# A click-through model on one core: the fourth and the last group share the PSUM banks, and one set of layers over 512 columns ends the kernel

## The diff under test

The fourth group (tiles 12 and 13) takes columns 0 to 255 of the two `ps_h0` banks and tiles 0 to 1 of `field_rows` and `pair_rows`, the last group columns 256 to 511 and tiles 2 to 3 (`PLACED`, `COLUMNS`). The layers of the fourth group no longer run during the last one. Instead one set of layers over 512 columns follows at the end, with the scores written by two activations of 256 columns. Waits of the last group's copies and loads on the fourth group's sums become waits on the third's (`OVER`), and its first sum doesn't wait for a hidden0. TensorE adds chunks 3 and 4 and the dense part ahead of chunk 5 without the wait on `multiplied`; before, chunks 3 to 5 came behind that wait. ACT's copies of fields each wait for the unit four before; before, every second one waited for the unit three before. The parts left out of the diff put `PLACED[r]` and `OVER[r]` into the other copies and loads in the same way.

```diff
@@ -74,9 +74,16 @@
     END = PHASES - 1
     WIDTH = [n * P for n in ABREAST]
+    PLACED = [slice(0, n) for n in ABREAST[:-1]] + [slice(ABREAST[-2], ABREAST[-2] + ABREAST[-1])]
+    COLUMNS = [slice(0, w) for w in WIDTH[:-1]] + [slice(WIDTH[-2], WIDTH[-2] + WIDTH[-1])]
+    LAYERS = GROUPS - 1
+    LAST_LAYERS = LAYERS - 1
+    DEEP = [n * P for n in ABREAST[:-2]] + [BANK]
+    OVER = [r - 1 for r in range(GROUPS - 1)] + [GROUPS - 3]
     LAST_NS = len(STAGES[END])
-    HELD = 3
+    HELD = 4
+    FOURTH = END - 1
     CHUNK_5_BEFORE = 23
     POOL_24 = 13
     POOL_25 = 17
@@ -245,12 +252,12 @@
         def side_by_side(r, laid):
             if ABREAST[r] == K:
                 return laid.rearrange("p q t b -> p (q t b)")
-            return laid[:, :, 0:ABREAST[r], :].rearrange("p q t b -> p q (t b)")
+            return laid[:, :, PLACED[r], :].rearrange("p q t b -> p q (t b)")
         def across(r, bank):
             if ABREAST[r] == K:
                 return bank
-            return bank[:, 0:WIDTH[r]].rearrange("p (q x) -> p q x", q=QUADS)
+            return bank[:, COLUMNS[r]].rearrange("p (q x) -> p q x", q=QUADS)
         def products(p, s):
             tiles = tiles_of(p)
...
@@ -293,21 +300,21 @@
                                      rows_T[Q * q:Q * (q + 1), j, :, 0:n, :].rearrange("p u k b -> p u (k b)"))\
                             .then_inc(passed[j], DMA)
                     if r:
-                        sp.wait_ge(lz_summed, MOVED * (r - 1) + j + 1)
+                        sp.wait_ge(lz_summed, MOVED * OVER[r] + j + 1)
                     sp.wait_ge(passed[j], DMA * QUADS * (r + 1))
-                    sp.dma_start(field_rows[:, j, :, 0:n, :].rearrange("p q k b -> p q (k b)"),
+                    sp.dma_start(field_rows[:, j, :, PLACED[r], :].rearrange("p q k b -> p q (k b)"),
                                  passage[j, :, :, :, 0:n * Q].rearrange("u e q x -> (u e) q x")).then_inc(rows_in[j], DMA)
             r = END
             sp.wait_ge(rows_turned, CH * (r + 1))
-            sp.wait_ge(lp_summed, (TAIL + 1) * r)
+            sp.wait_ge(lp_summed, (TAIL + 1) * (OVER[r] + 1))
             for q in range(QUADS // 2):
...
@@ -455,18 +462,18 @@
-            def make_hidden0_half(r):
+            def make_hidden0_half():
                 dve.wait_ge(half_summed, HALVES)
-                dve.wait_ge(h1_summed, r)
-                nc.vector.tensor_scalar(hidden0[:, 1, 0:WIDTH[r]], ps_h0[:, 1, 0:WIDTH[r]], lb_col[:, 1:2], 0.0, ALU.add, ALU.max)\
+                dve.wait_ge(h1_summed, LAST_LAYERS)
+                nc.vector.tensor_scalar(hidden0[:, 1, :], ps_h0[:, 1, :], lb_col[:, 1:2], 0.0, ALU.add, ALU.max)\
                     .then_inc(half_made, 1)
             dve.wait_ge(raw_in, DMA)
...
@@ -529,8 +536,8 @@
                 first, end = UNITS[p][u]
                 here = UNITS_BEFORE[p] + u
-                n = here + 1 - COPIES
-                if n >= 0 and n % 2:
+                n = here - COPIES
+                if n >= 0:
                     before = next(q for q in range(PHASES) if n < UNITS_BEFORE[q + 1])
                     last = UNITS[before][n - UNITS_BEFORE[before]][1] - 1
...
@@ -555,9 +562,9 @@
                 if u == 0:
                     act.wait_ge(pairs_turned, NPM * r + m + 1)
                     if r:
-                        act.wait_ge(lp_summed, (TAIL + 1) * (r - 1) + end)
+                        act.wait_ge(lp_summed, (TAIL + 1) * OVER[r] + end)
                 for q in range(QUADS):
-                    ins = nc.scalar.copy(pair_rows[Q * u:Q * (u + 1), first:end, q, 0:ABREAST[r], :],
+                    ins = nc.scalar.copy(pair_rows[Q * u:Q * (u + 1), first:end, q, PLACED[r], :],
                                          pairs_T[Q * q:Q * (q + 1), first:end, 0:ABREAST[r], u, :])
                 if u == PLACES - 1:
                     ins.then_inc(pairs_laid, 1)
...
@@ -567,36 +574,40 @@
-            def make_hidden0(r):
-                if r == 0:
+            def make_hidden0(y):
+                if y == 0:
                     act.wait_ge(mlp_in, DMA * MLP_LOADS)
                 else:
-                    act.wait_ge(h1_summed, r)
-                if r < END:
-                    act.wait_ge(lp_summed, (TAIL + 1) * (r + 1))
+                    act.wait_ge(h1_summed, y)
+                if y < LAST_LAYERS:
+                    act.wait_ge(lp_summed, (TAIL + 1) * (y + 1))
                 else:
+                    act.wait_ge(lp_summed, (TAIL + 1) * (FOURTH + 1))
                     act.wait_ge(half_summed, 1)
-                for h in range(HALVES if r < END else 1):
-                    nc.scalar.activation(hidden0[:, h, 0:WIDTH[r]], ps_h0[:, h, 0:WIDTH[r]], ACT.Relu, bias=lb_col[:, h:h + 1])\
+                for h in range(HALVES if y < LAST_LAYERS else 1):
+                    nc.scalar.activation(hidden0[:, h, 0:DEEP[y]], ps_h0[:, h, 0:DEEP[y]], ACT.Relu, bias=lb_col[:, h:h + 1])\
                         .then_inc(hidden0_made, 1)
-            def make_hidden1(r):
-                act.wait_ge(h1_summed, r + 1)
-                if r:
-                    act.wait_ge(logit_made, r)
-                nc.scalar.activation(hidden1[:, 0:WIDTH[r]], ps_h1[:, 0:WIDTH[r]], ACT.Relu, bias=b1_col[:, 0:1])\
+            def make_hidden1(y):
+                act.wait_ge(h1_summed, y + 1)
+                if y:
+                    act.wait_ge(logit_made, y)
+                nc.scalar.activation(hidden1[:, 0:DEEP[y]], ps_h1[:, 0:DEEP[y]], ACT.Relu, bias=b1_col[:, 0:1])\
                     .then_inc(hidden1_made, 1)
-            def make_scores(r):
-                act.wait_ge(logit_made, r + 1)
-                places = scores[:, :].rearrange("o (q b t) -> o q t b", q=QUADS, t=TILES)\
-                    [:, :, FIRST_TILE[r]:FIRST_TILE[r] + ABREAST[r], :]
-                nc.scalar.activation(places, ps_end[0:1, 0:WIDTH[r]].rearrange("o (q t b) -> o q t b", q=QUADS, b=Q),
-                                     ACT.Sigmoid, bias=bf_one[:, 0:1]).then_inc(scored, 1)
+            def make_scores(y):
+                act.wait_ge(logit_made, y + 1)
+                for r in ([y] if y < LAST_LAYERS else [FOURTH, END]):
+                    places = scores[:, :].rearrange("o (q b t) -> o q t b", q=QUADS, t=TILES)\
+                        [:, :, FIRST_TILE[r]:FIRST_TILE[r] + ABREAST[r], :]
+                    ins = nc.scalar.activation(places,
+                                               ps_end[0:1, COLUMNS[r]].rearrange("o (q t b) -> o q t b", q=QUADS, b=Q),
+                                               ACT.Sigmoid, bias=bf_one[:, 0:1])
+                ins.then_inc(scored, 1)
             for p in range(ROUNDS):
                 for u, (first, end) in enumerate(UNITS[p]):
@@ -604,11 +615,11 @@
                     if p:
                         if first == 0:
                             lay_last_pairs(p - 1)
-                        if first == 8:
+                        if first == 8 and p < END:
                             make_hidden0(p - 1)
-                        if first == 12:
+                        if first == 12 and p < END:
                             make_hidden1(p - 1)
-                        if first == 14:
+                        if first == 14 and p < END:
                             make_scores(p - 1)
                     if p == END:
                         if first == 16:
@@ -625,9 +636,9 @@
                 if p < END:
                     lay_last_rows(p)
             lay_last_pairs(END)
-            make_hidden0(END)
-            make_hidden1(END)
-            make_scores(END)
+            make_hidden0(LAST_LAYERS)
+            make_hidden1(LAST_LAYERS)
+            make_scores(LAST_LAYERS)
         @block.tensor
         def _(pe):
@@ -643,7 +654,7 @@
             def sum_lz(r, j):
                 if r == 0 and j == 0:
                     pe.wait_ge(wz_in, DMA * 2)
-                if r and j == 0:
+                if 0 < r < END and j == 0:
                     pe.wait_ge(hidden0_made, HALVES * r)
                 pe.wait_ge(rows_in[j], DMA * (r + 1))
                 for h in range(HALVES):
@@ -685,45 +696,53 @@
                 nc.tensor.matmul(across(r, ps_h1[:, :]), w1_dense[:, :], dense_of(r),
                                  start=True, stop=False)
-            def sum_h1(r):
+            def sum_last_dense():
+                pe.wait_ge(hidden1_made, LAST_LAYERS)
+                group = FIRST_TILE[FOURTH] // K
+                nc.tensor.matmul(ps_h1[:, :].rearrange("p (g q x) -> p g q x", g=2, q=QUADS), w1_dense[:, :],
+                                 dense_T[:, group, :, :, :].rearrange("d q (g t) b -> d g q (t b)", g=2),
+                                 start=True, stop=False)
+
+            def sum_h1(y):
                 for h in range(HALVES):
-                    if r == END and h:
+                    if y == LAST_LAYERS and h:
                         pe.wait_ge(half_made, 1)
```

(63 more changed lines are left out.)

## What the kernel has to compute

```python
# BATCH 2048, 26 fields, embeddings of 32, 13 dense inputs, layers of 256, 128 and 1
embed = tables[arange(26)[None, :], sparse_inputs]      # (2048, 26, 32)
p   = einsum('bfe,bge->bfg', embed, embed)
l_z = einsum('bfe,feh->bh', embed, w_z)
l_p = einsum('bfg,fgh->bh', p, w_p)
l_1 = relu(concatenate([l_z + l_p + l_b, dense_inputs], axis=-1))
h   = relu(l_1 @ W1 + b1)
return sigmoid(h @ Wf + bf)
```

## The kernel as it stood

| | before |
|---|---|
| median of 3 runs (lowest to highest) | 543.98 us (542.72 to 544.92) |
| the profiled execution's own time | 545.13 us |
| its span | 543.3 us |
| busy PE / DVE / ACT / POOL | 155.2 / 421.8 / 82.3 / 403.1 us |
| PE matmuls by line: L650 / L666 / L694 / L702 / L685 | 82.6 / 45.1 / 12.7 / 6.8 / 7.7 us |
| gathers, L336 | 416, 945 ns each, 393.2 us; 125.5 us of issue time between them |
| granted TensorE clock, mean | 0.604 |
| chain that ended last | POOL 73% of the span, issue 24%, DMA 1%, PE 1% |

### One profiled run, no edit

The page is one execution under the profiler, slowest core; times in us unless marked ns, Lnnn a source line. Parts: engine busy times, 40 slices in busy tenths (PEclk is TensorE's granted clock), DMA queues, the critical chain, the costliest instruction groups (busy, mean ns, idle before and its releaser), DMA issues.

```text
span 543.3 us, 1798 instructions
## 1 busy us (share of the span) xinstructions
PE 155.2 (29%) x244; PEld 63.5 (12%) x244; DVE 421.8 (78%) x280; ACT 82.3 (15%) x221; POOL 403.1 (74%) x430
## 2 busy tenths in 40 slices
PE   0020202411234026122027004440221743165146
PEld 0000000100011002000002001110000222043022
DVE  4204099899993459999998309899999999987993
ACT  0000000000060011100025002100006310151334
POOL 6777777777777777777777777777777777777772
PEclk9995556556557557665556556855655855565556
DMA  6243435251214334324312443434222342233320
GB/s 149 21 53 21 43 29 45 43 53 14 52 12 50 37 29 53 52 18 48 51 13 17 47 52 25 41 53 31 34 52 14 36 60 41 32 39 46 41 32 13
DMA packets 44571, 21.63 MB, mean 40 GB/s; under 512 B 24448, under 2 KB 42253, under 8 KB 44557
## 3 DMA queue, kind: packets, MB, share of 16 engines
q0 software_dynamic: 13312, 6.84, 23.9%
q1 hardware_dynamic: 31246, 14.67, 10.3%
HBM read 15.14 MB, written 6.30 MB: 39 GB/s over the span
## 4 chain that ended last, share of the span: by engine, by line
POOL 73%; issue 24%; DMA 1%; PE 1%; ACT 0%; DVE 0%; POOLq 0%
POOL rows L336 72%; DMA rows<-in_L_rec_tables,which 1%; POOL rows L360 1%; POOL rows L352 0%; PE ps_h L666 0%; PE ps_h L694 0%; DMA raw<-in_r_sparse_inputs 0%; PE ps_end L702 0%; ACT pair_rows L570 0%; ACT scores L598 0%; ACT hidden L591 0%; DVE pairs_T L451 0%; DVE wrap L375 0%; DVE which L383 0%; DVE bounded L378 0%
## 5 line engine op out<-in xcount | busy, mean ns | idle before, releaser
L336 POOL DMA_INDIRECT rows<-in_L_rec_tables,which x416 | 393.2, 945 | 128.3 <-issue 125.5
L402 DVE TENSOR_TENSOR prod<-ps_copy,rows 128x128 f32<-128x128 f32 (+35 forms) x130 | 198.8, 1569 | 102.4 <-ACT ps_copy L539 102.1
L416 DVE TENSOR_REDUCE pairs<-prod 128x40 f32<-128x1280 f32 (+19 forms) x66 | 193.1, 2931 | 0.0
L650 PE MATMUL ps_h<-field_rows,wz 128*128 128x512 f32 (+1 forms) x120 | 82.6, 844 | 232.9 <-DMA field_rows<-passage 232.1
L539 ACT COPY ps_copy<-rows 128x256 f32<-128x256 f32 (+3 forms) x60 | 20.9, 348 | 377.0 <-DMA rows<-in_L_rec_tables,which 376.8
L650 PEld LDWEIGHTS ps_h<-field_rows,wz 128*128 128x128 f32 x120 | 33.6, 305 | 280.9 <-DMA field_rows<-passage 226.7
L666 PE MATMUL ps_h<-pair_rows,w_pair 96*128 96x512 f32 (+5 forms) x80 | 45.1, 735 | 64.7 <-ACT pair_rows L560 64.4
L560 ACT COPY pair_rows<-pairs_T 32x384 f32<-32x384 f32 (+2 forms) x84 | 31.2, 372 | 62.6 <-DVE pairs_T L447 61.7
L666 PEld LDWEIGHTS ps_h<-pair_rows,w_pair 96*128 96x128 f32 (+2 forms) x80 | 21.8, 284 | 89.9 <-ACT pair_rows L560 56.6
L694 PE MATMUL ps_h<-hidden,w 128*128 128x512 f32 (+1 forms) x20 | 12.7, 779 | 59.2 <-ACT hidden L584 59.2
L435 DVE STREAM_TRANSPOSE rows_T<-rows 128x512 f32<-128x512 f32 (+2 forms) x35 | 19.6, 561 | 0.0
(11 more groups left out here) (24 smaller groups left out, 22.8 us busy)
## 6 DMA issues: line engine op xcount, KB each, us to landing
rows<-in_L_rec_tables,which POOLq DMA_INDIRECT x416, 3.4
passage<-rows_T SPq DMA_DIRECT2D x72, 64.0 KB, 2.7
field_rows<-passage SPq DMA_DIRECT2D x18, 256.0 KB, 3.2
passage<-rows_T SPq DMA_DIRECT2D x48, 32.0 KB, 2.2
field_rows<-passage SPq DMA_DIRECT2D x12, 128.0 KB, 3.1
wz<-in_L_rec_w_z SPq DMA_DIRECT2D x1, 768.0 KB, 5.6
w_pair<-in_w_low SPq DMA_DIRECT2D x1, 288.0 KB, 5.4
w_back<-in_w_high SPq DMA_DIRECT2D x1, 288.0 KB, 5.7
```

Of the source, the lines that this page charges most:

```text
L336: nc.gpsimd.indirect_dma_start(rows_of(p)[:, f, k, :], None, table_rows, bass.IndirectOffsetOnAxis(ap=which[:, t, f:f + 1], axis=0),).then ...
L402: ins = nc.vector.tensor_tensor(products(p, s)[:, :, at:at + high - low, :], own.broadcast_to([P, tiles, high - low, E]), rows_of(p)[:, lo ...
L416: nc.vector.tensor_reduce(pairs[:, 0:tiles_of(p), first:end], products(p, s), AX.X, ALU.add).then_inc(summed, 1)
L650: ins = nc.tensor.matmul(across(r, ps_h0[:, h, :]), wz[:, j, h * P:(h + 1) * P], side_by_side(r, field_rows[:, j, :, :, :]), start=(j == 0 ...
```

## On the chip

Change in run time: +0.52%.

The changed kernel takes 547.23 us (median of 11 runs, 545.73 to 548.45); the kernel before, timed beside it, took 544.14 us (11 runs). The ratio is 1.0052 with a 95% interval of 1.0037 to 1.0067: slower, by 2.0 to 3.6 us. Timed a second time it was 546.70 against 544.35 us, ratio 1.0049 (1.0031 to 1.0068).

What follows compares the result with a forecast made beforehand. The end was taken as bound by a serial chain: gathers until 523 us, POOL's last pairs until 533.8 us, then successive waits down to the scores. Added terms of 3.65 us gave 543.98 + 3.65 = 547.6 us, between 545.8 and 549.0.

Steps and rivals of the forecast that it cites:

- The freed time in the middle is time that nobody waited for: Fourth group's layers on ACT and PE, during POOL's gathers: removing them, like the looser waits, shortens nothing on the chain.
- Plus 3.65 us in the tail: Behind the last pair sum: wider matmuls, logit, activations and a second scores activation together add 3.65 us.
- plus 1.8 us for the two matmuls of the layer: L694 at the end, 256 to 512 columns: about 0.9 us per 256 columns at clock 0.50, plus 1.8 us.
- 0.85 for the logit: L702 at the end: took 1.01 us for 256 columns, widening adds 0.85 us.
- hidden1: Activation at the end going from 0.47 to 0.68 us: plus 0.2 us.
- up to the first layer's matmul: Activation of hidden0 at the end: plus 0.15 us, of which a part hides behind the second half's sum.
- 0.65 for the scores: Scores at the end: two activations of 0.68 us instead of one, plus 0.65 us.
- Chunk 5 at the lower clock may cost up to 0.6 us: PE just before the end: full clock of 530 to 535 us may move, up to 0.6 us more for chunk 5.
- The strongest way to the other side: Layers at full clock, last rows landing a microsecond earlier: 545.2 us; chance of within 0.5% was 0.22.
- the 2.65 us that were added on PE: Two L694 matmuls and the logit at the end: 2.65 us added on PE, halved if at full clock.

## Looking back

### Why the prediction was right, and which term was too large

The prediction was 547.6 us, between 545.8 and 549.0, and slower by over 0.5% with a chance of 0.74. Measured were 547.23 us and a ratio of 1.0052 (1.0037 to 1.0067). The ratio lies just past half a per cent, and its interval reaches to both sides of it. The direction and the place of the cost were right. That the time came within 0.4 us of the forecast is in part luck: the forecast added 3.65 us behind the last pair sum, and the first trace after shows 1.87 there.

**The main cause.** The last group's layers stand behind the last pair sum, at the very end of the kernel, and the change makes them twice as wide. With the widening alone put into the kernel before, it took 1.0041 (1.0023 to 1.0059) of its time; the whole change took 1.0052 and, timed again, 1.0049. With all of the change but the widening, and the fourth group's layers left out, the kernel took 1.0014 (0.9999 to 1.0029).

**"The freed time in the middle is time that nobody waited for": right, as far as could be measured.** The last gather starts at 522.16 us after and 522.11 before, though PE was busy 1.2 us less over the whole span and ACT 0.8 us less. The gathers, one after another on POOL, pace the kernel up to there. The kernel without the widening leaves room for a cost of the rest of between 0 and 1.6 us; if there is one, no trace shows where.

**"Plus 3.65 us in the tail": the right places, but TensorE's part was too large.** The tail is the stretch from the last pair sum to the scores. The forecast took every added column at the lower clock: plus 1.8 us for the two matmuls of the layer (two records each in the trace) and 0.85 for the logit. The first trace after showed plus 0.99 and 0.01. The price at that clock was not too high: before, the two matmuls took 2.05 us, or about 1.02 for each 256 columns, where the forecast had put 0.9. What it had wrong is that the clock would stay low. The activations were nearer: 0.21 us for hidden1 as forecast, 0.21 up to the first layer's matmul instead of 0.15, and 0.45 instead of 0.65 for the scores, as the second activation of 0.64 us runs partly under the first. In all that is 1.87 us; the last pair sum began 0.46 us earlier in that trace, so it ended 1.41 us later than the one before.

**Why TensorE's part was smaller.** In the traces of the changed kernel the granted clock doesn't stay at 0.50 to the end. Before, in the trace that the sum was taken from, the layers ran wholly at 0.50, with the four records of the layer in 2.05 us. Three traces of the changed kernel show the full clock from about 539.1, 535.8 and 536.2 us, and the four records, twice as wide, in 3.04, 1.98 and 1.98 us. PE had been busy for most of the time before each rise: in the first of them 3.84 of the 5 us up to 535, and 3.99 of the 4 us up to 539; in the other two 3.63 and 2.85 of the 5 us up to 535, and without a pause from there to the rise. But that alone doesn't bring it. These are two windows of the trace before:

```profile
535.00:537.00 2.00, 1.71 (x5) 1.18 (x4) 0.20 (x1) 0.57 (x2) 0.00 (x0) 0.50 0.00 0
537.00:539.00 2.00, 2.00 (x5) 1.05 (x4) 0.48 (x1) 0.11 (x1) 0.00 (x0) 0.50 0.00 0
```

PE was busy for 3.71 of the 4 us up to 539 there too, and the clock was still at 0.50 when the scores ended. In the three traces of the changed kernel the same instructions took 9.92, 8.79 and 8.56 us from POOL's last addition to the scores. In the page "TensorE: Matmul & The Clock Gate" of the Trainium skill, the section on the HAM clock gate says that the same kernel shows a different number of matmuls at the lower clock from run to run; by that rule the tail would vary with the run, and these traces agree (9.92, 8.79 and 8.56 us).

Over the traces with wide layers (the three, one with the widening alone at 9.30 us and one with TensorE's old order at 8.97) the stretch averages 9.11 us. Over the three with narrow ones (the kernel before at 8.05, the change without the widening at 7.05, the kernel before with TensorE's new order at 7.62) it is 7.57. That is 1.5 us for the widening, from few traces, which spread over 1.4 us when wide and 1.0 when narrow. The whole time of these same executions agrees: the five wide ones took 546.10 us on average and the three narrow ones 544.70, 1.4 us apart, and what lies outside the stretch is the same on average within 0.2 us.

The medians over all runs say more, 3.1 and 2.4 us for the change, with intervals that begin at 2.0 and 1.7, and 1.3 to 3.2 us for the widening alone. So the traces account for about half of the first and two thirds of the second. Whether the executions without a trace had the full clock later or lost time elsewhere stays open.

**"Chunk 5 at the lower clock may cost up to 0.6 us": the slower chunk came, the cost didn't.** Chunk 5 is the last of the six chunks of rows that PE adds up. Its records before:

```profile
531.80 1.13 PE L650 MATMUL ps_h<-field_rows,wz 128*128 128x256 f32 x4 [1.84 <-DMA field_rows<-passage]
```

In the first trace after, with the first matmuls on pair sums behind it:

```profile
529.56 2.07 PE L661 MATMUL ps_h<-field_rows,wz 128*128 128x256 f32 x4 [0.24 <-DMA field_rows<-passage]
...
532.57 2.08 PE L677 MATMUL ps_h<-pair_rows,w_pair 95*128 95x256 f32 x4 [0.93 <-ACT pair_rows L567]
```

It took 2.07 us instead of 1.13 but began 2.24 us sooner, and PE then stood idle for 0.93 us, waiting for pair sums. Before, the full clock from about 529.9 to 533.3 us fell where the chain went through POOL, whose last addition began at 533.48 us. TensorE's new order alone, put into the kernel before, took 1.0002 (0.9992 to 1.0013) of its time. That the order decides where the clock rises was tried and fell: with the old order put back into the changed kernel the full clock came at about 535.8 us, ahead of the layers, and the kernel took 1.0030 (1.0012 to 1.0048).

**"The strongest way to the other side": the clock came, and it gives back more than was reckoned.** The prediction let the full clock halve the 2.65 us that were added on PE and the last rows land a microsecond earlier, and wrote 545.2 us for what adds up to 545.3. In two of the three traces the layers did run wholly at the full clock. Their records took 1.98 us and the logit 1.02, against 2.05 and 1.01 before at the lower one, so nothing was left of the 2.65. The later rows landed early too, but by less than a microsecond and not always: POOL's second product, which waits for them, began at 525.67, 525.66 and 526.58 us instead of 526.11. Even so, no run of the changed kernel took less than 545.4 us.

### What to carry to other kernels

Merging two small sets of layers into one can save time only if both stood on the chain that ends last. Here one of them cost no time, as it ran under the gathers, and joining it to the other moved it behind the last piece of input, where every column counts. Before such a change, list what comes after the last piece of input and ask whether it grows. Where the granted clock has two levels near the end, price TensorE's part of that list at both: a sum taken from one trace takes over the level of that trace. Here the same stretch of one kernel took between 8.56 and 9.92 us in three traces.

### What the runs showed of the hardware

- The granted clock's rise at the end fell at about 539.1, 535.8 and 536.2 us in three executions of one kernel, in which the stretch from the last pair sum to the scores took 9.92, 8.79 and 8.56 us. That is a spread of a quarter of a per cent of the whole time.
- Two matmuls over 512 columns at the full clock (1.98 us for four records) take less than two over 256 at the lower one (2.05), so in one pair of traces doubling the columns looks free.
- A sigmoid over 1x256 took 0.68 us and two in a row 1.13, much as one over 1x512 (1.11, the median of the scores' activations before): splitting the scores in two cost next to nothing beyond the columns. The activations from PSUM with a bias column took 0.47 us at 128x256 and 0.69 at 128x512. In the page "ScalarE: Activation LUTs" of the Trainium skill, the section on what ACT_TABLE_LOAD costs gives 280 ns plus 0.833 ns a column for an activation with a bias column, by which 0.49 and 0.71 us are estimated: the trace agrees to 0.02 us. The sigmoid's 0.68 and 1.11 us are above it, and there the measurement decides.
